# A fused attention and expert layer: the first two heads projected into their operand tiles, set-up work spread over steps, sums on GpSimd

**Profiler page.** How to read it: one execution, slowest core, us unless ns; L and a number is a source line. 1 busy time by engine, 2 the same in 40 slices (tenths; PEclk the granted TensorE clock), 3 DMA queues, 4 the chain that set the end, 5 groups by cost and what they waited for, 6 DMA issues and landing times.

```text
span 554.5 us, 10431 instructions
## 1 busy us (share of the span) xinstructions
PE 530.9 (96%) x2773; PEld 440.4 (79%) x2773; DVE 477.1 (86%) x837; ACT 410.1 (74%) x737; POOL 89.3 (16%) x106
## 2 busy tenths in 40 slices
PE   4579999999999999999999999999999999999997
PEld 3457888878988888888888888888888888888876
DVE  6786999996647999999999999999999999999994
ACT  3755888881216888888888888888888888888884
POOL 6233873002204742000000010000000010000000
PEclk9788999999999999999999999999999999999999
DMA  5897765553554655555555555555555555555610
GB/s 152 195 234 180 191 166 141 121 146 110 154 152 117 174 136 125 133 134 132 131 119 120 121 123 121 129 135 132 130 122 120 123 122 121 126 132 132 134 37 21
DMA packets 62673, 74.12 MB, mean 134 GB/s; under 512 B 8720, under 2 KB 35888, under 8 KB 62640
## 3 DMA queue, kind: packets, MB, share of 16 engines
q1 hardware_dynamic: 61616, 71.62, 54.3%
q0 software_dynamic: 1024, 2.10, 1.3%
HBM read 11.29 MB, written 4.72 MB: 29 GB/s over the span
## 4 chain that ended last, share of the span: by engine, by line
PE 94%; DVE 4%; DMA 1%; issue 1%; ACT 0%; SPq 0%; DVEq 0%; ACTq 0%
PE M L1045 11%; PE OUT L1089 11%; PE OUT L1090 11%; PE SC L1058 11%; PE SC L1059 11%; PE OUT L1091 10%; PE OUT L1122 10%; PE OUT L1153 3%; PE OUT L1154 3%; PE OUT L1155 3%; PE OUT L1219 2%; PE M L1219 2%; PE M L1138 1%; PE SC L1208 1%; DMA qk_raw<-in_L_attn_K 1%; PE SC L1210 1%
## 5 line engine op out<-in xcount | busy, mean ns | idle before, releaser
L830 DVE TENSOR_REDUCE negmax<-M 128x1 fp32r<-128x512 f32 x256 | 170.4, 687 | 34.3 <-PE M L1045 30.6
L670 ACT ACTIVATE probs<-SC 128x1024 f32<-128x1024 f32 x128 | 133.4, 1042 | 71.7 <-PE SC L1059 71.7
L839 DVE TENSOR_TENSOR p_lo<-probs,p_hi 128x1024 fp32r<-128x1024 f32 x128 | 155.2, 1212 | 1.9 <-ACT p_hi L679 1.9
L679 ACT ACTIVATE p_hi<-SC 128x1024 fp32r<-128x1024 f32 x128 | 133.9, 1046 | 0.0
L1045 PE MATMUL M<-k_hl,q_hh 128*128 128x512 f32 x256 | 98.4, 426 | 8.2 <-DMA k_hl<-lo_made 3.8
L1058 PE MATMUL SC<-q_hh,k_hl 128*128 128x512 f32 x256 | 101.5, 397 | 0.1
L1059 PE MATMUL SC<-q_ml,k_1h 128*128 128x512 f32 x256 | 101.4, 396 | 0.0
L1090 PE MATMUL OUT<-p_hi,xa 128*128 128x512 f32 x252 | 100.2, 398 | 0.0
L1089 PE MATMUL OUT<-p_hi,xa 128*128 128x512 f32 x252 | 100.1, 397 | 0.0
L1091 PE MATMUL OUT<-p_lo,xa 128*128 128x512 f32 x252 | 99.5, 395 | 0.0
L663 ACT ACTIVATE y_sb<-OUT,rden 128x128 f32<-128x128 f32 x248 | 78.2, 375 | 0.2
(11 more groups left out here) (174 smaller groups left out, 595.3 us busy)
## 6 DMA issues: line engine op xcount, KB each, us to landing
q_hh<-hi_made SPq DMA_DIRECT2D x124, 128.0 KB, 2.4
k_hl<-hi_made SPq DMA_DIRECT2D x62, 128.0 KB
k_hl<-lo_made SPq DMA_DIRECT2D x62, 128.0 KB
q_ml<-lo_made SPq DMA_DIRECT2D x62, 128.0 KB, 2.4
k_1h<-hi_made SPq DMA_DIRECT2D x62, 128.0 KB, 2.4
w_cur<-W SPq DMA_DIRECT2D x56, 128.0 KB, 2.0
w_cur<-in_L_ffn_w SPq DMA_DIRECT2D x16, 256.0 KB, 3.0
expert_rows_in<-eo SPq DMA_DIRECT2D x1, 1280.0 KB, 6.4
```

The lines of the kernel that those rows point to most:

```text
L670: act.activation(probs[half][:, :], SC[half][:, :], ACT.Exp, scale=SCALE)
L679: act.activation(p_hi[s.par][:, half * 2:half * 2 + 2, :].rearrange("p n t -> p (n t)"), SC[half][:, :], ACT.Exp, scale=SCALE).then_inc(p_ ...
L830: dve.tensor_reduce(negmax[s1.par][:, j % 2, j // 2 * 32:j // 2 * 32 + 1], M[j % 2][:, :], AX.X, ALU.max, negate=True).then_inc(max_ok, 1)
L839: dve.tensor_tensor(lo, probs[half][:, :], hi.bitcast(fp32), ALU.subtract).then_inc(p_lo_ok, 1)
```

**Timings so far.**

| What | Value |
|---|---|
| Median of three runs | 556.64 us |
| Profiled execution, its own time | 556.34 us |
| Its span | 554.5 us |
| PE, DVE, ACT, POOL busy | 530.9, 477.1, 410.1, 89.3 us |
| Granted TensorE clock, mean | 0.985 |
| PE in 40 slices, tenths | 4579999999999999999999999999999999999997 |
| PE clock in 40 slices, tenths | 9788999999999999999999999999999999999999 |
| L830 DVE row maxima, 256 of them | 170.4 us, 687 ns each |
| L892 DVE sum into acc, one of them | 0.67 us |
| Step to step in the middle, by the shift matmuls L1138 at 326.94 and 334.26 us | 7.32 us |

**Reference program.**

```python
# x: (4, 512, 128); Q, K: (16, 64, 128); VO: (16, 128, 128); 8 experts, hidden 512, capacity 320
xn = layernorm(x)
xq = einsum('btd,hrd->bthr', xn, Q);  xk = einsum('bud,hrd->buhr', xn, K)
attn = softmax(einsum('bthr,buhr->bthu', xq, xk) / sqrt(128), axis=3)
a = einsum('bthu,bud,hde->bte', attn, xn, VO)
# top-1 gate: expert = argmax(softmax(tokens @ wg)), kept while its place in the expert is < 320
h = relu(dispatched @ w1[e] + b1[e]);  expert_out = h @ w2[e] + b2[e]
out = x + a + gate * expert_out[expert, place]
```

**Modification.** Heads 0 and 1 are projected alone, with weights that hold each head's 64 rows twice (W_twice), so that both halves of the operand tiles come out of the product in place and ScalarE and VectorE write them there. Q and K are loaded in halves. The inverse root is made by GpSimd with a power in place of ScalarE's square root and VectorE's reciprocal. Statistics, normalising, transposes and low parts of batches 1 to 3, the logits and the routing are dealt out over steps 0 to 9; VO, the clears of rows_in and the scatters over steps 0 to 14; the gathers after the experts over later steps. GpSimd's larger clears wait for the first normalised tokens. The experts move from quad 3 to quad 4. The sum into acc goes from VectorE to GpSimd, with two y_sb in place of one. The core of the diff:

```diff
-    EXPERTS_AT = 3
+    EXPERTS_AT = 4
+    WRITTEN_OUT = set(range(EXPERTS_AT + 1)) | {b * PER_BATCH for b in range(B)}
+    DIRECT = 2
-        y_sb = sb("y_sb", [P, NT, D])
+        y_sb = [sb(f"y_sb{i}", [P, NT, D]) for i in range(2)]
@@ sync
-                    sp.dma_start(qk_raw[:, 0, :, :], Q.rearrange("(g two) r d -> (two r) g d", two=2)).then_inc(qk_raw_in, 16)
-                    sp.dma_start(qk_raw[:, 1, :, :], K.rearrange("(g two) r d -> (two r) g d", two=2)).then_inc(qk_raw_in, 16)
+            load_x(0)
+            load_qk(0)
+            load_x(1)
+            load_qk(1)
+            load_x(2)
+            load_x(3)
@@ gpsimd
+            def inverse_root(part, t0, t1):
+                pool.wait_ge(var_ok, part + 1)
+                pool.tensor_tensor(ln[:, 1, t0:t1], ln[:, 0, t0:t1], minus_half[:, t0:t1], ALU.pow).then_inc(inv_ok, 1)
+            inverse_root(0, 0, NT)
+            pool.wait_ge(xn_ok, NT)
...
+            def one(quad, k, batch):
+                s2 = Step(quad, k - 2)
+                if s2.real() and not (isinstance(s2.n, int) and s2.n >= HEADS - 2):
+                    b = s2.b if isinstance(s2.n, int) else batch
+                    pool.wait_ge(y_ok, s2.n * 2 + 2)
+                    if s2.at_least(1):
+                        pool.wait_ge(acc_ok, s2.n)
+                    pool.tensor_tensor(acc[:, b, :, :], acc[:, b, :, :], y_sb[s2.par][:, :, :], ALU.add).then_inc(acc_ok, 1)
...
+                elif part == (2, 2):
+                    pool.wait_ge(zero_ok, 64)
+                    pool.wait_ge(idx_ok, 3)
+                    scatter(0, 3)
@@ scalar
+            def twice_high(i):
+                act.wait_ge(w_made, i + 1)
+                act.activation(W_twice[:, 0, i, :, :, :], WT[i][:, 0:P].rearrange("d (h r) -> d h r", h=2)
+                               .unsqueeze(2).to_broadcast([D, 2, 2, R]), ACT.Copy).then_inc(twice_hi, 1)
+            def direct_keys(h, made):
+                act.wait_ge(direct_made, made)
+                act.activation(k_1h[h][R:P, :], DIRECT_K[h][R:P, :], ACT.Copy).then_inc(direct_hi, 1)
+                act.activation(k_hl[h][0:R, :], DIRECT_K[h][0:R, :], ACT.Copy).then_inc(direct_hi, 1)
+            def direct_queries(h, made):
+                act.wait_ge(direct_made, made)
+                act.activation(q_hh[h][:, :], DIRECT_Q[h][:, :], ACT.Copy).then_inc(direct_hi, 1)
...
+                elif (quad, k) == (1, 0):
+                    high_tokens(1)
@@ vector
-                if s2.real() and not ends:
-                    dve.wait_ge(y_ok, s2.n * 2 + 2)
-                    a = acc[:, bass.ds(s2.b, 1), :, :].rearrange("p o n d -> p (o n) d")
-                    dve.tensor_tensor(a, a, y_sb[:, :, :], ALU.add).then_inc(acc_ok, 1)
+            def direct_keys(h, high):
+                dve.wait_ge(direct_hi, high)
+                dve.tensor_tensor(k_hl[h][R:P, :], DIRECT_K[h][R:P, :], k_1h[h][R:P, :].bitcast(fp32), ALU.subtract).then_inc(direct_lo, 1)
...
+                elif (quad, k) == (1, 0):
+                    low_tokens(1)
@@ tensor
+            def direct(o, h, i):
+                w = [W_twice[:, part, i, h, :, :].rearrange("d two r -> d (two r)") for part in range(2)]
+                pe.matmul(o, w[0], xp[:, 0, 0, :], start=True, stop=False)
+                pe.matmul(o, w[1], xp[:, 0, 0, :], start=False, stop=False)
+                pe.wait_ge(xp_ok, 1)
+                pe.matmul(o, w[0], xp[:, 0, 1, :], start=False, stop=True).then_inc(direct_made, 1)
+            pe.wait_ge(qk_raw_in[0], 32)
+            transpose_weights(0)
+            transpose_weights(1)
             transpose_tokens(0)
+            pe.wait_ge(twice_ok, 1)
+            pe.wait_ge(xp_hi_ok, 1)
+            direct(DIRECT_K[0], 0, 1)
+            pe.wait_ge(twice_ok, 2)
+            direct(DIRECT_Q[0], 0, 0)
+            direct(DIRECT_Q[1], 1, 0)
+            maxima(Step(0, 0), range(0, 2))
+            pe.wait_ge(w_ok, 2)
+            direct(DIRECT_K[1], 1, 1)
+            maxima(Step(0, 0), range(2, NT))
+            project(Step(0, 2))
+            shift(Step(0, 0))
+            project(Step(0, 3))
+            pe.wait_ge(qk_raw_in[1], 32)
+            pe.wait_ge(direct_lo, 3)
             transpose_weights(2)
             transpose_weights(3)
...
+            def behind(quad, k):
+                if not isinstance(quad, int):
+                    return
+                n = quad * 4 + k
+                if n in (3, 4, 5, 6, 8):
+                    pe.wait_ge(p_hi_ok, n * 2 + 2)
+                if (quad, k) == (0, 3):
+                    transpose_tokens(1)
+                elif (quad, k) == (1, 0):
+                    transpose_tokens(2)
+                elif (quad, k) == (1, 1):
+                    transpose_tokens(3)
+                elif (quad, k) == (1, 2):
...
+                    last.then_inc(logits_made, 1)
```

More of the change, by code:

```diff
@@ L100, in attention_and_experts @@
         p_lo = [sb(f"p_lo{i}", [P, NT, T], fp32r) for i in range(2)]
+        W_twice = p_lo[1][:, 0:2, :].rearrange("d a t -> d (a t)").rearrange("d (s i h two r) -> d s i h two r", s=2, i=2, h=DIRECT, two=2)
         o_sb = [sb(f"o_sb{i}", [D, T]) for i in range(2)]
@@ L165, in attention_and_experts @@
         x_in = [sem(f"x_in{b}") for b in range(B)]
-        vo_in = sem("vo_in")
+        vo_in = [sem(f"vo_in{quarter}") for quarter in range(4)]
+        vo_pad_ok = sem("vo_pad_ok")
         wg_in = sem("wg_in")
@@ L184, in attention_and_experts @@
         pool_step = sem("pool_step")
-        qk_raw_in = sem("qk_raw_in")
+        qk_raw_in = [sem(f"qk_raw_in{i}") for i in range(2)]
+        direct_made = sem("direct_made")
+        direct_hi = sem("direct_hi")
+        direct_lo = sem("direct_lo")
         pad_ok = sem("pad_ok")
@@ L217, in attention_and_experts @@
         eo_out = [sem(f"eo_out{i}") for i in range(2)]
-        gathered = sem("gathered")
+        gathered = [sem(f"gathered{b}") for b in range(B)]
         w_in = [sem(f"w_in{i}") for i in range(2)]
@@ L261, in at_least, with laid, direct @@
                 return not isinstance(self.n, int) or self.n >= n
+            def laid(self):
+                return self.quad + (0 if self.slot < DIRECT else 1)
+            def direct(self):
+                return isinstance(self.n, int) and self.n < DIRECT
         def steps(eng, one):
[L266 to L309, removed]
-        def laid_out(eng, quad, k, *sems):
[L314 to L319, removed]
+            quad = 0
@@ new lines, in steps @@
+            while quad < QUADS:
+                if quad in WRITTEN_OUT or quad == QUADS - 1:
+                    if quad == EXPERTS_AT:
+                        yield "experts"
+                    for k in range(6 if quad == QUADS - 1 else 4):
+                        one(quad, k, None)
+                        yield quad, k
+                    quad += 1
+                else:
+                    end = quad
+                    while end < QUADS - 1 and end not in WRITTEN_OUT:
+                        end += 1
+                    with eng.Fori(quad, end) as looped:
+                        for k in range(4):
+                            one(looped, k, quad // PER_BATCH)
+                    quad = end
@@ L360, in one @@
-            def one(quad, k):
+                sp.dma_start(k_1h[s.slot][R:P, :].bitcast(fp32), hi_made[made.par][halves[half], :].bitcast(fp32)).then_inc(k_1h_in[s.slot], 16)
+            def one(quad, k, batch):
                 s, a3, a4, a6 = Step(quad, k), Step(quad, k + 3), Step(quad, k + 4), Step(quad, k + 6)
                 if a4.real():
[L364 to L380, removed]
+                    if k % 2 == 0:
+                        sp.wait_ge(lo_ok, a4.n - 1)
@@ L434, in expert_io @@
                         load_w2(e + 1, 1 - q)
[L437 to L458, removed]
@@ L473, in _ @@
-            expert_io(E - 1, 1, ahead=False, second=False)
-            store_rows(E - 1, 1)
-            with sp.Fori(EXPERTS_AT, QUADS - 2) as quad:
-                for k in range(4):
-                    one(quad, k)
-            for k in range(4):
-                one(QUADS - 2, k)
-            for b in range(B):
-                sp.wait_ge(rows_added, b + 2 if b < B - 1 else B)
-                if b < B - 1:
-                    sp.dma_start(out_v[:, b, :, :], acc[:, b, :, :]).then_inc(stored, 16)
@@ L487, in _ @@
-            for half in range(2):
-                sp.wait_ge(acc_ok, HEADS + 1 + half)
-                tiles = slice(half * 2, half * 2 + 2)
-                sp.dma_start(out_v[:, B - 1, tiles, :], acc[:, B - 1, tiles, :]).then_inc(stored, 16)
+            queries, keys = Step(0, 2), Step(0, 3)
+            sp.wait_ge(lo_ok, 1)
+            for s, half in ((queries, 0), (keys, 1)):
+                lay_out_queries(s, half, queries)
+                lay_out_low_queries(s, half, queries)
+            sp.wait_ge(lo_ok, 2)
@@ new lines, in _ @@
+            for s, half in ((queries, 0), (keys, 1)):
```

(175 more changed lines are left out.)

616 lines of the change are left out of this document (327 added, 289 removed).

**Forecast.** The prediction took TensorE to bound the kernel from the third head on. A start 11 us earlier, less 5 us of moved work and perhaps 1 us of waits, left net 5.5 to 6 us: 550.8 us, range 546 to 556.

**Effect.** Change in run time: +0.81%.

After the change the median is 561.23 us (560.67 to 562.12, four runs), against 557.08 us for the kernel before in the same comparison (four runs, the three that gave 556.64 among them). The ratio is 1.0081, with a 95% interval of 1.0046 to 1.0116. The forecast was 550.8 us, 546 to 556, and faster.

The account below looks back on a forecast made before the run.

Parts of the forecast that it names:

- The start gives 11 us by the third step.: First two steps: direct projection and set-up moved out start the third step near 38.5 us instead of 49.8, 11 us earlier.
- About 6 us come back in the later steps: Steps where TensorE is full: moved token transposes and logits cost 5 us, new waits on ScalarE's exponentials maybe 1 us more.
- the added work stalling TensorE and dropping its clock: Rival in steps 4 to 9: one such stretch of 9 us gives about 560 us; slower by over 0.5% had chance 0.11.
- Only the start can give time.: Whole kernel: a normal step's matmuls stay as they were, so any gain must come from the start, where TensorE waits.
- The sums on GpSimd count for zero.: Every step: moving acc's sums to GpSimd frees 0.67 us of VectorE, which isn't the limit, so zero gain was counted.
- GpSimd holding VectorE back: Rival in 62 steps: GpSimd's sum delays VectorE's p_lo; 0.15 us a step gives about 560 us; slower had chance 0.11.

**Why the prediction was wrong.**

**The main cause.** The change made the start 14.2 us shorter, up to the fifth head's row maxima; gave back 12.1 us in the steps into which it moved the set-up; and lost 7.4 us in the expert block. The forecast had no term for the block, and that term alone turns 2 us ahead into 5.4 us behind. Its main cause is the order in which SyncE issues DMAs around the block: ten DMAs of the step before now stand ahead of the third expert's rows. With SyncE's order put back alone, the stretch across the block fell from 59.75 to 54.53 us, and the ratio to the kernel before from 1.0081 to 1.0041 (561.23 us against 557.08, and 557.11 against 555.08 in another comparison). That is 2.2 us of the median where the stretch gives 5.2; the ten runs of that kernel spread over 5.6 us. With the scatters of the token rows and both parts of the first expert's weights made earlier too, the stretch fell to 52.71 us (52.33 before the change) and the median was 555.77, ratio 0.9987 (0.9966 to 1.0008). And the kernel before, given only SyncE's new order, took 560.31 us where it took 555.88 unchanged on the same chip.

The block explains why the kernel became slower, not the whole miss. Between the forecast of 550.8 us and the profiled execution of 561.79 lie 11.0 us: the block is 7.4 of them, the set-up moved into later steps cost 6 to 7 us more than was said, and the start gave about 3 us more than was said. With nearly all of the block's loss removed the kernel is level with the one before (the 2 us lie within that interval), not the forecast 1% faster.

**"The start gives 11 us by the third step."** Right in direction, and more than said: the first row maxima start at 13.67 us (14 was said, 18.48 before) and the third step at 35.09 (38.5 was said, 49.80 before). Two things did it. Projecting the first two heads straight into their operand tiles took out the copy that TensorE had waited 3.75 us for. And the steps took 7.7 to 8.3 us, not 9: with the set-up taken out from between them, TensorE's longest wait between 20 and 50 us is 1.72 us, and its clock doesn't fall. Between 40 and 50 us the granted clock is 1.00, the upper of its two levels (2.4 GHz), where its mean was 0.67 before.

**"About 6 us come back in the later steps"** (5 us of moved transposes and logits, and up to 1 us of waits). This term was sized at half of what it measured: 12.1 us came back. The work itself was sized right, what surrounds it was not. Three times four transposes take 1.1 us, the logits 3.5 and the matmuls that count the tokens' places in the experts 0.6, in sum 5.2 where 5 was said. The waits were put at 1 us and are 3.4 us: 2.3 us because the transposes use a bank of the scores, which VectorE reads only behind its first two row maxima and the reciprocals, and 1.1 us around the routing. With those reads moved ahead of the maxima, the three steps with transposes cost 2.5 us instead of 4.57. In the profiled execution the clock fell behind the logits as well (0.87 over that step), which took 1.1 us more than in an execution where it stayed up (12.93 against 11.79 us). The rest, some 2.4 us, lies in short gaps that the list of waits doesn't name, and its cause stays open. The rival that was named, the added work stalling TensorE and dropping its clock, thus came in part; by itself it would have left the kernel 2 us ahead. That the rivals were priced at about 560 us, near the 561.23 measured, is luck: most of the loss came from the block.

**"Only the start can give time."** This is the step that failed. A normal step's matmuls are indeed left alone, but the prediction then counted the expert block, which the change moves by four steps, at nothing, without a reason and without a rival for it; it measured 7.4 us. The trace before has what it takes to see it: the rows of the third expert were asked for at 124.05 us and used at 128.90, 4.85 us later, and such a load takes 2.4 us (median) from issue to landing, so some 2.4 us were to spare. Ten DMA issues, 6.25 us in all, put ahead of it should by these rows cost about 3.8 us (an estimate); TensorE waited 3.60. The wait then costs twice. It is idle time first, and the 24 matmuls behind it take 4.66 us instead of 3.07, at a granted clock of 0.63 instead of 1.00. The Trainium skill, "TensorE: Matmul & The Clock Gate", section "HAM oscillation — how this bites in real kernels", describes that shape: a wait for DMA lowers the clock and the next stretch starts cold. This trace agrees: of the 5.22 us that SyncE's order gave back, 2.9 us were busy time of the same matmuls.

**"The sums on GpSimd count for zero."** Right for TensorE: a step in the middle takes 7.33 us against 7.32, and with the sums back on VectorE it takes 7.33 too. The rival that was named, GpSimd holding VectorE back, is there but harmless: the subtraction that makes p_lo takes 1298 ns on average between 200 and 500 us instead of 1213 (1211 with the sums back on VectorE), and VectorE, busy for 81% of the span, still has slack. The Trainium skill, "GPSIMD Engine Reference", section "Specifications", says that GpSimd shares its SBUF interfaces with VectorE and contends with instructions that read two SBUF inputs. The rows agree: a sum over 128 x 512 takes 2.07 us beside that subtraction and 1.28 us where it ran clear of it. In the kernel after, the sums don't lengthen the block: the one in front of it ended at 149.88 us, ahead of the high part of the first weights (150.15 to 150.76) that GpSimd's low part waited for, and with the sums back on VectorE the block took 60.15 us. Such a sum came into the way only when SyncE's order, the scatters and the high part had been moved up: it ran from 149.18 to 151.27 us with the low part behind it, and with the low part moved ahead of it the block fell from 55.61 to 52.71 us.

**What to carry to other kernels.**

When a change regroups work by step, list for each engine what now stands ahead of each load or small operation that a bound engine will wait for, the DMA-issuing engine above all; here a load asked for 4.85 us ahead of its use didn't survive ten more DMA issues (6.25 us) ahead of it. Work moved from idle time into steps where TensorE is full costs its matmuls and, if it borrows a bank, also the time until that bank is read: place the read first. A saving at the start is only kept if every later block is left as it was, so compare step by step, by one instruction that occurs once a step, before judging the whole. And when one queue has been put right, look again: the next order, on another engine, may now be the limit.

**What the runs showed of the hardware.**

The granted clock can fall while TensorE is listed as busy. The 32 logits matmuls, of 16 and 8 columns each, take 3.5 us at full clock, and what follows them differs between executions of code that is the same up to there. With SyncE's order put back alone the step took 11.79 us at a clock of 1.00. With the scatters and the first expert's low weights moved as well it took 15.13 us at 0.77, although those further edits lie in later steps. Its timeline shows the fall in the middle of the logits, and what precedes it are these narrow matmuls, 0.11 us from one to the next and 0.21 us behind the fall:

```profile
79.57 0.25 PE L1358 MATMUL SC<-wg_r,xp 128*128 128x8 f32 x1
79.68 0.27 PE L1357 MATMUL SC<-wg_r,xp 128*128 128x16 f32 x1
79.80 0.35 PE L1358 MATMUL SC<-wg_r,xp 128*128 128x8 f32 x1
...
83.15 0.63 PE L1246 MATMUL SC<-q_hh,k_hl 128*128 128x512 f32 x1
```

This is 3.3 us of spread from one place. The ten runs of the kernel with all these edits spread from 553.24 to 557.67 us, and the mean granted clock goes with it: 0.999 and 1.000 in the two shortest, 0.992 to 0.996 in the four longest. Only the profiled one, the longest, shows where its clock fell, so the place isn't shown for the others. GpSimd's power on 128 x 4 elements, which replaced ScalarE's square root and VectorE's reciprocal on the way to the first tokens, took 1.05 us.

The clock rows aren't always to be taken at their word. In the kernel after, the matmuls of 512 columns from 10.45 to 13.43 us start 0.43 us apart, as matmuls of this size did between 38 and 46 us in the kernel before at the lower clock, and from 14.13 us on the same kind start 0.23 us apart; yet the granted clock from 0 to 20 us reads 1.00 throughout.
